# Attention and feed-forward block: row maxima over tiles of 64 queries, score and mask products in quarters of the TensorE array

### What is the reference?

```python
def block(x, w_qkv, w_proj, b_proj, w_gate, w_up, w_down):
    xn = layernorm(x)
    Q, K, V = split_heads(xn @ w_qkv)              # 16 heads of 8
    Q, K = apply_rope(Q), apply_rope(K)
    attn = einsum('bqhd,bkhd->bhqk', Q, K) * 8 ** -0.5
    attn = where(causal, attn, -1e9)
    attn = softmax(attn)
    s = einsum('bhqk,bkhd->bqhd', attn, V).reshape(B, S, dim) @ w_proj + b_proj
    h = silu(xn @ w_gate_dequantised.T) * (xn @ w_up_dequantised.T)
    g = silu(h @ w_down_dequantised.T)
    return x + s * g
```

### Which lines change?

- The maxima are taken over tiles of 64 queries. The output's partitions 0 to 63 are the queries of one head of the row half, 64 to 127 those of the other. A tile m has 64 (m + 1) columns of keys; five PSUM tiles hold m = (7), (6, 0), (5, 1), (4, 2), (3).
- Each score and mask product of `max_tile` fills 64 rows by 64 columns of the array (a quarter), four products for one block. `pick` and `fall` lose their second half and the steps that made it.
- Each product of `exp_tile` is split into two of 64 keys each.
- The turn of the shift rows becomes six products of 32 columns of `msp` (two for each 32 output rows, added up) instead of two transposes; `mT` is 96 x 64 instead of 48 x 128, and the transfer into the rows of Q has 48 pieces of 64 for each half instead of 24 of 128.
- Some of TensorE's waits are preceded by one that is always met (`wait_apart`).

```diff
--- before.py
+++ after.py
@@ -23,9 +23,13 @@
 ROW_TILES = 2
 TILES = 10
 M_TILES = 5
+M_PARTS = 8
+MT_ROWS = ROW_TILES * SHIFTS * 2 * M_PARTS
+
+M_HELD = ((7,), (6, 0), (5, 1), (4, 2), (3,))
 RING = 3
 O_BANK = 7
-PREPARED = 12
+PREPARED = 8
 
 
 EARLY = {3: (0, 1, 2), 4: (3, 4), 5: (5, 6, 7), 6: (8, 9)}
@@ -116,12 +120,14 @@
         QA, KA = (QK[:, side, :, :, :] for side in range(2))
 
 
-
-        pick, fall = sb("pick", [P, 2, P], bf16), sb("fall", [P, 2, HALF], bf16)
+        pick, fall = sb("pick", [P, 2, HALF], bf16), sb("fall", [P, 2, HALF], bf16)
         PT = sb("PT", [P, 2, GH, 1280])
         Vb = sb("Vb", [P, TB, 2, GH, 2, 32])
-        rmax, rmid = sb("rmax", [P, 2, ROW_TILES, 2, TB]), sb("rmid", [P, GH * TB])
-        msp, mT = sb("msp", [P, P], bf16), sb("mT", [3 * GH * TB, 2, P], bf16)
+
+        rmax, rmid = sb("rmax", [P, 2, ROW_TILES, M_PARTS]), sb("rmid", [P, ROW_TILES * M_PARTS])
+
+
+        msp, mT = sb("msp", [P, MT_ROWS + M_PARTS], bf16), sb("mT", [MT_ROWS, 2, HALF], bf16)
         rl = sb("rl", [P, TB, 8])
 
 
@@ -202,19 +208,13 @@
 
         def max_blocks(t):
 
-            if t < 2:
-                return [(0, t, 3)]
-            if t < 4:
-                return [(0, t - 2, 2), (384, t - 2, 0)]
-            return [(0, 0, 1), (256, 1, 1)]
+            return [(sum(HALF * (n + 1) for n in M_HELD[t][:at_]), m) for at_, m in enumerate(M_HELD[t])]
 
         def diagonals(bank_, t):
 
-            if t < 2:
-                return bank_[:, 384:512].rearrange("p (n k) -> p n k", n=1)
-            if t < 4:
-                return bank_[:, 256:512].rearrange("p (n k) -> p n k", n=2)
-            return bank_.rearrange("p (n c) -> p n c", n=2)[:, :, P:2 * P]
+            first = M_HELD[t][0]
+            blocks = bank_.rearrange("p (n k) -> p n k", k=HALF)
+            return blocks[:, first:first + 1, :] if len(M_HELD[t]) == 1 else blocks[:, first:M_PARTS:M_PARTS - 1 - first, :]
 
 
         ITEMS = []
@@ -364,8 +365,8 @@
                 wait_apart(sp, e_done, b * (TILES * NG) + TILES * (g - NG + 1), idf_in, 16)
                 for r in range(ROW_TILES):
                     first = HALF * r + SHIFT_ROW
-                    sp.dma_start(QA[first:first + SHIFTS, g % NG, :, :].rearrange("a h (i q) -> a (h i) q", q=P),
-                                 mT[24 * r:24 * r + 24, g % 2, :]).then_inc(shift_in[g % 2], 16)
+                    sp.dma_start(QA[first:first + SHIFTS, g % NG, :, :].rearrange("a h (m q) -> a (h m) q", q=HALF),
+                                 mT[MT_ROWS // 2 * r:MT_ROWS // 2 * (r + 1), g % 2, :]).then_inc(shift_in[g % 2], 16)
 
             def step(b, g):
                 if not isinstance(b, int) or b > 0 or g > 0:
@@ -449,20 +450,10 @@
...
-            for f in range(2):
-                nc.gpsimd.affine_select(out=pick[low_rows, f, :], in_=pick[low_rows, f, :], compare_op=ALU.not_equal, fill=1.0,
-                                        base=HALF * f, pattern=[[-1, P]], channel_multiplier=1).then_inc(pool_prep, 1)
+            nc.gpsimd.affine_select(out=pick[low_rows, :, :], in_=pick[low_rows, :, :], compare_op=ALU.not_equal, fill=1.0,
+                                    base=0, pattern=[[0, 2], [-1, HALF]], channel_multiplier=1).then_inc(pool_prep, 1)
...
@@ -476,9 +467,9 @@
 
                 wait_apart(pool, mt_done, b * NG + g, pool_prep, PREPARED)
                 wait_apart(pool, red_done, b * (M_TILES * NG) + M_TILES * (g + 1), pool_prep, PREPARED)
-                top = rmax[:, g % 2, :, :, :].rearrange("p r h i -> p r (h i)")
+                top = rmax[:, g % 2, :, :]
                 mid = rmid[:, :].rearrange("p (r m) -> p r m", r=ROW_TILES)
-                part = [msp[:, 0:3 * GH * TB].rearrange("p (r a m) -> p r a m", r=ROW_TILES, a=3)[:, :, a, :]
+                part = [msp[:, M_PARTS:].rearrange("p (r a n m) -> p r a n m", r=ROW_TILES, a=3, n=2)[:, :, a, 0, :]
                         for a in range(3)]
                 for stage in range(4):
                     if stage == 0:
@@ -679,7 +670,7 @@
                 wait(act, mt_done, b * NG + g + 1)
 
                 wait(act, shift_in[g % 2], b * 64 + 32 * ((g - 2) // 2 + 1))
-                nc.scalar.activation(mT[:, g % 2, :], src[0:3 * GH * TB, 0:P // 2].bitcast(bf16),
+                nc.scalar.activation(mT[:, g % 2, :], src[0:MT_ROWS, 0:HALF],
                                      ACT.Copy).then_inc(mt_copied, 1)
 
             def batch(b, first, final=False):
@@ -860,16 +851,9 @@
                 if t == 0:
 
                     wait(dve, msp_ready, b * NG + g - 1)
-                top, src = rmax[:, g % 2, :, :, :], src or m_ps[(M_TILES * g + t) % 2]
-                if t < 4:
-                    if t < 2:
-                        last = nc.vector.tensor_reduce(top[:, :, t, 3], src[:, :, :], AX.X, ALU.max)
-                    else:
-                        nc.vector.tensor_reduce(top[:, :, t - 2, 2], src[:, :, 0:384], AX.X, ALU.max)
-                        last = nc.vector.tensor_reduce(top[:, :, t - 2, 0], src[:, :, 384:512], AX.X, ALU.max)
-                else:
-                    last = nc.vector.tensor_reduce(top[:, :, :, 1], src[:, :, :].rearrange("p r (h k) -> p r h k", h=2),
-                                                   AX.X, ALU.max)
+                top, src = rmax[:, g % 2, :, :], src or m_ps[(M_TILES * g + t) % 2]
+                for col, m in max_blocks(t):
+                    last = nc.vector.tensor_reduce(top[:, :, m], src[:, :, col:col + HALF * (m + 1)], AX.X, ALU.max)
                 last.then_inc(red_done, 1)
 
             def hidden(b, c):
@@ -1091,38 +1075,40 @@
             def exp_tile(b, g, k):
                 if not exists(b, g):
                     return
-                wait_free(pe, b, "exp", g, k)
+                wait_free(pe, b, "exp", g, k, apart=True)
                 if k == 0:
-                    wait(pe, shift_in[g % 2], b * 64 + 32 * (g // 2 + 1))
+                    wait_apart(pe, shift_in[g % 2], b * 64 + 32 * (g // 2 + 1), idf_in, 16)
                 rows = ROWS + SHIFTS
                 for col, h, j in exp_blocks(k):
                     at_row = HALF * (h % 2)
-                    last = nc.tensor.matmul(at("exp", g, k)[:, col:col + S - P * j],
-                                            KA[at_row:at_row + rows, g, h // 2, P * j:P * (j + 1)],
-                                            QA[at_row:at_row + rows, g, h // 2, P * j:S],
-                                            start=True, stop=True)
+                    for f in range(2):
+                        key = P * j + HALF * f
+                        last = nc.tensor.matmul(at("exp", g, k)[HALF * f:HALF * (f + 1), col:col + S - P * j],
+                                                KA[at_row:at_row + rows, g, h // 2, key:key + HALF],
+                                                QA[at_row:at_row + rows, g, h // 2, P * j:S],
+                                                start=True, stop=True)
                 last.then_inc(e_done, 1)
 
             def max_tile(b, g, t, dst=None):
                 if not exists(b, g):
                     return
                 n = b * (M_TILES * NG) + M_TILES * g + t
-                wait(pe, red_done, n - 1 if dst is None else n)
+                wait_apart(pe, red_done, n - 1 if dst is None else n, idf_in, 16)
                 slot = g % NG
                 if t == 0:
-                    wait(pe, aug_in[slot], (b + g // NG) * 32 + 32)
+                    wait_apart(pe, aug_in[slot], (b + g // NG) * 32 + 32, idf_in, 16)
                 dst = dst or m_ps[(M_TILES * g + t) % 2]
-                for f in range(2):
-                    for r in range(ROW_TILES):
-                        rows = slice(HALF * r, HALF * (r + 1))
-                        out = diagonals(dst[:, r, :], t)[:, :, HALF * f:HALF * (f + 1)]
-                        nc.tensor.matmul(out, pick[rows, f, :], fall[rows, 0:out.shape[1], :], start=(f == 0),
-                                         stop=False, skip_group_check=True)
-                for col, h, i in max_blocks(t):
-                    for r in range(ROW_TILES):
-                        last = nc.tensor.matmul(dst[:, r, col:col + P * (i + 1)],
-                                                QA[HALF * r:HALF * r + ROWS, slot, h, P * i:P * (i + 1)],
-                                                KA[HALF * r:HALF * r + ROWS, slot, h, 0:P * (i + 1)],
+                quarters = [(r, h, slice(HALF * r, HALF * (r + 1)), slice(HALF * h, HALF * (h + 1)))
+                            for h in range(2) for r in range(ROW_TILES)]
+                for r, h, rows, half in quarters:
+                    out = diagonals(dst[half, r, :], t)
+                    nc.tensor.matmul(out, pick[rows, h, :], fall[rows, 0:out.shape[1], :], start=True,
+                                     stop=False, skip_group_check=True)
+                for col, m in max_blocks(t):
+                    for r, h, rows, half in quarters:
```

(22 more changed lines are left out.)

### Where does the old version spend its time?

The page is one execution under the profiler, slowest core; times in us unless marked ns, Lnnn a source line. Parts: engine busy times, 40 slices in busy tenths (PEclk is TensorE's granted clock), DMA queues, the critical chain, the costliest instruction groups (busy, mean ns, idle before and its releaser), DMA issues.

```text
span 316.9 us, 10650 instructions
## 1 busy us (share of the span) xinstructions
PE 305.2 (96%) x3463; PEld 163.7 (52%) x3463; DVE 269.2 (85%) x385; ACT 249.7 (79%) x503; POOL 192.5 (61%) x369
## 2 busy tenths in 40 slices
PE   5999999999899999999999999999999999999995
PEld 5576567376374645444555445545544545445332
DVE  4989858688887999999999989999999999999314
ACT  2677874555445799999899898999999989999962
POOL 6313462445621289988856865875685685595682
PEclk9999999999999999999999999999999999999999
DMA  7910678617521634553664573464255353351122
GB/s 208 257 36 0 166 181 252 162 39 200 150 51 44 163 100 116 158 131 102 184 162 96 173 204 92 108 183 119 57 151 147 80 152 94 106 164 54 43 68 68
DMA packets 39042, 39.78 MB, mean 126 GB/s; under 512 B 6966, under 2 KB 28902, under 8 KB 39014
## 3 DMA queue, kind: packets, MB, share of 16 engines
q1 hardware_dynamic: 38870, 39.35, 46.8%
q10 hardware_dynamic: 144, 0.07, 0.1%
HBM read 20.43 MB, written 18.58 MB: 123 GB/s over the span
## 4 chain that ended last, share of the span: by engine, by line
PE 81%; DVE 5%; SPq 5%; issue 3%; DMA 3%; ACT 2%; POOL 1%; POOLq 0%; DVEq 0%
PE o_ps L1146 23%; PE bank L1100 13%; PE m_ps L1123 12%; PE m_ps L1119 6%; PE bank L1044 5%; PE m_ps L1063 4%; PE m_ps L1070 4%; SPq L331 2%; PE m_ps L1080 2%; PE o_ps L1070 2%; PE m_ps L1078 2%; PE bank L1087 2%; PE bank L1063 2%; PE bank L1170 2%; DMA QK<-scratch 1%
## 5 line engine op out<-in xcount | busy, mean ns | idle before, releaser
L754 ACT ACTIVATE PT<-bank 128x512 f32<-128x512 f32 x320 | 167.2, 602 | 12.4 <-PE bank L1100 10.7
L519 POOL TENSOR_SCALAR_AFFINE_SELECT PT<-PT 128x512 f32<-128x512 f32 x128 | 79.2, 634 | 41.2 <-ACT PT L754 41.2
L1100 PE MATMUL bank<-QK 51*128 51x384 bf16 (+3 forms) x512 | 97.2, 298 | 1.2 <-ACT PT L754 0.7
L1146 PE MATMUL o_ps<-PT,Vb 128*32 128x512 f32 (+3 forms) x1024 | 88.4, 441 | 0.2 <-issue 0.2
L866 DVE TENSOR_REDUCE rmax<-m_ps 128x2 f32<-128x1024 f32 x64 | 75.6, 1220 | 6.2 <-PE m_ps L1123 5.6
L1123 PE MATMUL m_ps<-QK 48*128 48x384 bf16 (+3 forms) x512 | 75.3, 296 | 0.0
L868 DVE TENSOR_REDUCE rmax<-m_ps 128x2 f32<-128x768 f32 x64 | 61.0, 954 | 5.2 <-PE m_ps L1123 4.7
L1100 PEld LDWEIGHTS bank<-QK 51*128 51x128 bf16 x512 | 39.4, 94 | 36.7 <-ACT PT L754 24.7
L1119 PE MATMUL m_ps<-fall,pick 64*128 64x128 bf16 (+1 forms) x640 | 56.2, 208 | 1.6 <-DVE rmax L866 0.8
L471 POOL TENSOR_TENSOR parts<-rest,parts 128x1024 bf16<-128x1024 f32 (+1 forms) x8 | 19.8, 2472 | 35.2 <-ACT parts L670 35.2
L1119 PEld LDWEIGHTS m_ps<-fall,pick 64*128 64x128 bf16 x640 | 28.3, 94 | 24.2 <-issue 9.4
(11 more groups left out here) (125 smaller groups left out, 387.6 us busy)
## 6 DMA issues: line engine op xcount, KB each, us to landing
QK<-scratch SPq DMA_DIRECT2D x64, 192.0 KB, 3.7
stage<-ropc SPq DMA_DIRECT2D x14, 256.0 KB, 2.0
scratch<-parts SPq DMA_DIRECT2D x8, 384.0 KB, 3.9
scratch<-parts SPq DMA_DIRECT2D x16, 192.0 KB, 3.8
scratch<-parts SPq DMA_DIRECT2D x24, 128.0 KB, 2.5
scratch<-parts SPq DMA_DIRECT2D x8, 256.0 KB, 3.6
FT<-stage SPq DMA_DIRECT2D x7, 256.0 KB, 3.6
SU<-rstage SPq DMA_DIRECT2D x7, 256.0 KB, 3.3
```

The costliest lines, as they stand in the source:

```text
L519: nc.gpsimd.affine_select(out=blk, in_=blk, compare_op=ALU.is_ge, fill=0.0, base=0, pattern=[[0, GH], [1, P]], channel_multiplier=-1).then ...
L754: nc.scalar.activation(dst, src, ACT.Exp, scale=SCALE).then_inc(exp_done, 1)
L1100: last = nc.tensor.matmul(at("exp", g, k)[:, col:col + S - P * j], KA[at_row:at_row + rows, g, h // 2, P * j:P * (j + 1)], QA[at_row:at_ro ...
L1146: last = nc.tensor.matmul(bank[O_BANK][32 * c:32 * c + 32, P * j:S], Vb[:, j, half, c, gl, :], PT[:, gg % 2, c, KEY_COL[j]:KEY_COL[j] + S ...
```

### How long did it take before?

| | before |
|---|---|
| median of 3 runs | 318.45 us (318.37 to 318.99) |
| the profiled execution | 318.96 us, span 316.9 us |
| granted TensorE clock | 0.999 |
| TensorE (PE) busy | 305.2 us, 96%, 3463 products |
| VectorE (DVE) busy | 269.2 us, 85% |
| ScalarE (ACT) busy | 249.7 us, 79% |
| GpSimd (POOL) busy | 192.5 us, 61% |
| chain of waits, by engine | PE 81%, DVE 5%, SPq 5%, issue 3%, DMA 3%, ACT 2%, POOL 1% |

### What was predicted before the run?

TensorE's order of work was taken to set the end, with VectorE and ScalarE close behind. Net 0.2 us a group gave 6.5 us over 32 groups, counted as 5.5 after ScalarE's share: 313.0 us, range 306 to 322.

### Faster or slower?

Change in run time: +1.9%.

The changed kernel takes 324.62 us (median of 4 runs, 324.06 to 325.61) where the kernel before takes 318.46 us (318.37 to 318.99): 6.2 us more. The ratio is 1.0193, with a 95% interval of 1.0166 to 1.0221. The profiled execution's span is 322.3 us; the granted clock is 0.998.

What follows compares the result with a forecast made beforehand.

Steps and rivals of the forecast that it cites:

- a term for each change of work: TensorE, per group: masks 0.2 us less, scores 0.08 less, shift products 0.07 more, exponentials' products free if halves overlap.
- the time of VectorE to fall by 12 us: VectorE's maxima: 4608 elements in eight instructions instead of 5120 in seven, 0.39 us less a group.
- quarters of the array (64 rows by 64 columns) to work side by side: TensorE's masks: four in quarters go by together in about 0.06 us however short, 0.2 us less a group.
- ScalarE would take back a part: ScalarE: its work doesn't shrink and could be compressed by about 8% at most, so 5.5 us remain of 6.5.
- the 0.2 us that the sum has for each: TensorE's groups: net saving of 0.2 us of a group, 6.5 us over 32 groups.
- Its strongest way to slower: TensorE: bf16 column quarters over the same rows don't overlap, 61 us more, 379 us; slower in all had chance 0.23.
- The milder one: TensorE: issue of 36 more products at 15 ns adds 17 us against 10 us saved by fewer columns, near 325.
- the split of the exponentials' products as free: TensorE's products for the exponentials keep their columns and double in number, at no cost if halves overlap.

### Why was the prediction wrong?

The cause of the slower kernel is a wait that is always met, added to the real one at each maxima tile and each tile of exponentials' products on TensorE. Put alone into the kernel before, it made 318.5 us into 322.9 us. With the work of the change kept, TensorE's groups written out with constants and the met waits left out, the kernel took 318.1 us, against 318.9 us for the kernel before written out in the same way. Of the 6.2 us, 4.5 are shown in the old kernel by the waits alone, where four groups then take 25.96 us against 26.00 in the changed kernel and 25.27 before. The other 1.7 us went when the met waits were left out and the loop was written out together. Writing out gained nothing in the old kernel, and in six early groups of the changed kernel, which are written out in either form, 38.33 us fell to 37.47 without the waits. But about 1 us of the loss lies in a single group that took 7.32 us where it had taken 6.25; why stays open.

Point by point:

- The prediction forecast 313.0 us, and its sum had a term for each change of work and none for the waits, which the diff shows. That is the step that failed: a term put at nothing, without a reason, that measured 4.5 us by itself. The wait that is always met moves the real one into an instruction of its own, and at the top of a turn of the loop the weight load that had started 0.03 us behind the one ahead of it started 0.38 us behind.
- It took the time of VectorE to fall by 12 us. The maxima alone, count times mean, went from 204.2 to 192.1 us, at the prices forecast: 959 ns for 768 elements, 416 for 256. VectorE as a whole fell by 14.3 (269.2 to 254.9). This was right and was worth nothing.
- It took quarters of the array (64 rows by 64 columns) to work side by side, with 0.06 us for four masks of 128 columns instead of 0.13. This was right too. The last stretch of a group, from its eighth tile of exponentials' products to the values, went from 0.87 to 0.70 us.
- It had that ScalarE would take back a part, 1 us of 6.5. This is the second step that failed, by its size: with the waits out of the way at most 0.8 us was left of the 6.5, 318.1 us against 318.9. Of four groups, two save the 0.2 us that the sum has for each (6.06 to 5.83, 6.24 to 6.06 us), and the two in which ScalarE has a 512-wide copy more to do give it back (6.37 to 6.63, 6.59 to 6.66). ScalarE was busy 46.0 of 50 us, and 45.6 without the quarters, and what VectorE saved became idle time (20.5 us waiting for products where it had been 7.5). An engine with 8% idle time in the mean can still hold up a ring of three banks at some places of a turn. The size is measured; that ScalarE is the one that holds it is read from the traces.
- Its strongest way to slower, in which products in the two column halves of the array follow one another, at 379 us, didn't happen. The milder one, 36 more products at 15 ns and 325 us, named a time close to the measured one by luck, with a wrong mechanism: with the products all there and the waits away, the time is 318.1 us.
- It priced the split of the exponentials' products as free and didn't see what it is for. With the maxima's products in quarters and the exponentials' whole, the kernel took 337.3 us; with the maxima's whole and the exponentials' in quarters, 347.9 us. A step of 512 columns takes 0.22 us from start to start where the shape stays, and 0.32 to 0.34 us where it changes between 64x128 and 64x64, about 0.10 us for a change at the places read.

### What carries over to other kernels?

Price every line of a diff on a full engine's queue, also those that do no work: a wait that is always met cost 4.5 us over 480 tiles, much of it at the top of a loop's turn, and a weight load that comes late shows it while the engine still counts as busy. Keep products that lie next to each other on TensorE in one shape; when some are cut into quarters, cut all. And before saving work on one engine of three that are nearly full, ask which of them hands over the banks: the 12 us off VectorE's maxima here became idle time.

### What did the runs show of the hardware?

- Four bf16 products in quarters of the array (64 rows by 64 columns) run side by side: four masks of 128 columns have passed 0.06 us after they start, four score products of 512 columns 0.22 us after.
- From 64x128 products of 512 columns to 64x64 ones and back, 0.32 to 0.34 us go by from start to start, where the same columns without a change of shape take 0.22. The rule of the Trainium skill's page TensorEngine Tiling (Array Packing), Key Properties, that a change of mode drains TensorE, agrees.
- A wait that is always met, added to a product's own, adds about 0.2 us at some places, most at the top of a loop's turn: 0.38 and 0.45 us between starts that were 0.22 and 0.24 us apart. One group later in the same run the same steps take 0.22 us with the added waits too (213.26, 213.48, 213.70).
- A loop with waits against registers costs TensorE nothing measurable here: written out with constants the kernel before takes 318.85 us for 318.48.
